# VectorE adds the experts' bias, the first chunk comes in two halves, register tables are loaded by eight, and all orders are rewritten

**Profile.** One profiled execution on the slowest core, in us unless ns is written; L12 is line 12 of the kernel. 1 busy time (PEld: TensorE's weight loads), 2 busy tenths in 40 slices (PEclk: granted clock), 3 DMA queues, 4 the chain that ended last, 5 costly groups with the idle time before them and its releaser, 6 DMA issues.

```text
span 281.1 us, 6861 instructions
## 1 busy us (share of the span) xinstructions
PE 265.3 (94%) x1982; PEld 230.6 (82%) x1982; DVE 221.2 (79%) x828; ACT 189.8 (68%) x441; POOL 156.0 (56%) x175
## 2 busy tenths in 40 slices
PE   8899999998999999999999979999988879899993
PEld 6576677676988899999999979998887558778893
DVE  3998987996886755546466669886989999999996
ACT  2785868243456585355654547599998979899981
POOL 3100777777777777777776665765165732503230
PEclk9999999999999999999999999999999999999999
DMA  6997111113542112243342974247236344612533
GB/s 201 315 406 250 47 51 57 49 54 89 153 125 69 57 50 67 78 110 100 98 114 78 292 216 124 82 127 247 78 109 149 71 189 132 164 37 75 184 119 112
DMA packets 31220, 36.02 MB, mean 128 GB/s; under 512 B 4792, under 2 KB 24386, under 8 KB 30928
## 3 DMA queue, kind: packets, MB, share of 16 engines
q1 hardware_dynamic: 26864, 27.13, 33.4%
q0 software_dynamic: 4320, 8.47, 8.9%
HBM read 22.97 MB, written 14.12 MB: 132 GB/s over the span
## 4 chain that ended last, share of the span: by engine, by line
PE 66%; DVE 17%; issue 5%; ACT 5%; DMA 3%; POOL 2%; SPq 1%; DVEq 0%; POOLq 0%; ACTq 0%
PE PS L580 17%; PE PS L588 8%; PE PS L551 5%; PE PS L532 4%; PE PS L510 4%; PE PS L666 3%; PE PS L516 3%; PE PS L677 3%; PE PS L524 3%; DMA XB<-yc_scratch 2%; PE PS L484 2%; PE PS L566 2%; PE PS L461 2%; DVE XA L1100 2%; POOL yc_scratch L2435 2%
## 5 line engine op out<-in xcount | busy, mean ns | idle before, releaser
L2435 POOL DMA_INDIRECT yc_scratch<-YS,XS x71 | 72.9, 1027 | 38.4 <-ACT YS L1968 22.5
L580 PE MATMUL PS<-XG,XT 128*128 128x128 f32 x568 | 71.3, 276 | 0.4 <-issue 0.4
L580 PEld LDWEIGHTS PS<-XG,XT 128*128 128x128 f32 x568 | 67.1, 192 | 1.0 <-issue 1.0
L2412 POOL DMA_INDIRECT xs_scratch<-XA,POS x32 | 31.6, 988 | 24.7 <-issue 24.7
L1317 DVE TENSOR_TENSOR HHE<-EP,PS 128x256 f32<-128x256 f32 x71 | 28.7, 416 | 20.0 <-ACT EP L1961 16.3
L588 PE MATMUL PS<-WE,HHE 128*128 x284 | 40.7, 278 | 3.1 <-DVE HHE L1317 2.9
L1961 ACT ACTIVATE EP<-PS 128x256 f32<-128x256 f32 x71 | 26.8, 386 | 20.3 <-PE PS L580 20.2
L588 PEld LDWEIGHTS PS<-WE,HHE 128*128 128x128 f32 x284 | 35.9, 192 | 5.3 <-issue 5.2
L1329 DVE COPY XT<-WE 128x512 f32 x71 | 30.0, 441 | 9.5 <-PE PS L580 7.0
L2412 POOL DMA_INDIRECT xs_scratch<-XB,POS x32 | 31.4, 982 | 9.7 <-issue 9.4
L1968 ACT ACTIVATE YS<-PS,XS 128x128 f32<-128x128 f32 x71 | 25.5, 369 | 11.5 <-PE PS L588 10.3
(11 more groups left out here) (222 smaller groups left out, 567.1 us busy)
## 6 DMA issues: line engine op xcount, KB each, us to landing
XS<-xs_scratch SPq DMA_DIRECT2D x71, 65.0 KB
XB<-yc_scratch SPq DMA_DIRECT2D x8, 512.0 KB, 4.6
WE<-in_we SPq DMA_DIRECT2D x1, 3072.0 KB, 14.6
X<-in_x SPq DMA_DIRECT2D x8, 256.0 KB, 5.2
out<-X SPq DMA_DIRECT2D x8, 256.0 KB, 2.2
S<-wf_scratch SPq DMA_DIRECT2D x7, 257.0 KB, 2.8
XB<-wf_scratch SPq DMA_DIRECT2D x6, 257.0 KB, 3.0
yc_scratch<-YS,XS POOLq DMA_INDIRECT x71, 2.6
```

Of the source, the lines that this page charges most:

```text
L580: m = e.matmul(PS[k][:, f * 128:(f + 1) * 128], WC[:, u % 4, f * 128:(f + 1) * 128], XG[:, g % 2, j * 128:(j + 1) * 128], start=True, stop ...
L2412: e.indirect_dma_start(out=xs, out_offset=bass.IndirectOffsetOnAxis(ap=POS[:, s, t:t + 1], axis=0), in_=T[:, t, :], in_offset=None, bounds ...
L2435: e.indirect_dma_start(out=yc, out_offset=bass.IndirectOffsetOnAxis(ap=XS[:, g % 4, j, 128:129].bitcast(U32), axis=0), in_=YS[:, u % 8, :] ...
```

**Starting point.**

| | us |
|---|---|
| median of three executions | 286.26 (285.66 to 288.36) |
| the profiled execution | 282.87 |
| its span (first to last instruction) | 281.1 |
| busy in the span: PE, DVE, ACT, POOL | 265.3, 221.2, 189.8, 156.0 |

**Computes.**

```
xn = layernorm(x)
f  = xn @ W.T + b;  s = softmax(f f^T + distance_bias) f          # per batch of 256
g  = silu( shared_ffn(xn) + sum over the top 2 of 8 experts of w_e * (silu(xn Wg_e) * (xn Wu_e)) Wd_e )
x  = x + s * g
xn = layernorm(x)
w  = xn @ Wqkv.T;  Pi = softmax over the 16 heads of normed w^2;  s = -(w*Pi)/(1+dots) @ Wout.T + bout
e  = argmax of a small net on each batch's last token             # one expert per batch
g  = silu( xn + 0.3 * (((gelu(xn W1_e + b1_e)) W2_e + b2_e) Wo + bo) )
x  = x + s * g
```

**Patch.**

- `add_bias` goes from POOL's list to DVE's; `expand` stays on POOL.
- Chunk 0 is loaded, normalised and turned in two halves (`load_half`, `stats_first`, `norm_first`, `turn_first`); `gate(0)` is two matmuls of 256 columns. The load of `WA` goes behind that of chunk 1. `WARM` goes from 32 to 18.
- `table` loads eight entries, once per eight units.
- `ends()` goes ahead of `fetch(0)`; ACT's first `down_e` waits for its landing.
- All lists get new orders, with other PSUM banks. What the prediction speaks of is shown, with several calls to a line.

```diff
-WARM = 32
+WARM = 18
...
-                EI[row:row + 1, u:u + nu[u // 4]], engines=(engine,), ...
+                EI[row:row + 1, u:u + 8], engines=(engine,), ...
...
-            load_x(0)
+            load_half(0)
             e.dma_start(C[:, 0:129], D["consts"][:, 0:129]).then_inc(d_id, 16)
-            e.dma_start(WA[:, :], D["wa"]).then_inc(d_wa, 16)
+            load_half(1)
             e.dma_start(WB[:, :], D["wb"]).then_inc(d_wb, 16)
             load_x(1)
+            e.dma_start(WA[:, :], D["wa"]).then_inc(d_wa, 16)
             load_x(2)
...   SP's list
             copy_w1()
+            ends()
             fetch(0)
...
             fetch(10)
-            ends()
...
             fetch(39)
+            load_w2()
             fetch(40)
...
             fetch(43)
-            store_b()
+            collect(0)
             fetch(44)
-            collect(0)
...
             fetch(47)
-            load_w2()
             fetch(48)
             collect(1)
+            collect(2)
             fetch(49)
...
             fetch(52)
-            collect(2)
...
             expert1(3)
+            expert1(4)
             collect(6)
             collect(7)
-            expert1(4)
...   PE's list, head
             warm(WARM)
+            turn_first(1)
             turn_in(0,4)
-            features(0,0) gate(0,5) gate(1,7) turn_in(1,1) up(0,3) features(1,5,s_sg,1) turn_in(2,1,s_xt,2)
+            features(0,3) gate(0,7) features(1,4) turn_in(1,6) gate(1,2) features(2,6) features(3,5) up(0,1) turn_in(2,3)
...   PE's list, into the softmaxes
-            scores(2,6) turn_m(0,7,s_sh,7) down(7,4) turn_m(1,2,s_experts,1) scores(3,1) mix(0,5)
+            down(7,5) turn_f(6,1,s_experts,1) turn_m(0,7,s_emax,2) turn_m(1,2) scores(2,4) scores(3,6) mix(0,3)
...   PE's list, into the units
-            mix(12,4) mix(13,3) turn_m(15,6) gate_up(0,1) gate_up(1,2,s_s,11)
+            scores(15,4) gate_up(0,1) mix(12,5) turn_m(14,4,s_emax,16) turn_m(15,3) mix(13,6) gate_up(1,4,s_shift,15)
...   DVE's list, head
-            stats0(0) norm0(0) stats0(1) stats0(2) norm0(1) norm0(2) stats0(3) features(0,0)
+            stats_first() stats0(0) norm_first() norm0(0) stats0(1) features(0,3) norm0(1) stats0(2) features(1,4) norm0(2) stats0(3)
...   DVE's list, first collected chunks
-            hidden(40,6) add_results(0) choose_w(44) hidden(41,0) choose_w(45) add_results(1) add_shared(0) hidden(42,6)
+            hidden(38,0) add_results(0) choose_w(44) add_shared(0) choose_w(45) hidden(39,3) hidden(40,6) choose_w(46) hidden(41,2) hidden(42,0) choose_w(47) add_results(1)
...   POOL's list
-            add_bias(0) ... add_bias(7)
...   DVE
+            def add_bias(c):
+                e.wait_ge(p_x1, c + 1)
+                e.wait_ge(d_bb[c % 2], 32 * (c // 2 + 1))
+                xn = four(XA, c).rearrange("p (b i) d -> p b i d", b=2)
+                e.tensor_tensor(xn, xn, BB[:, c % 2, :, :, :].broadcast_to([128, 2, 2, 128]), ALU.add).then_inc(s_xnb, 1)
```

More of the change, by code:

```diff
@@ L784, in _ @@
[L784 to L793 removed]
+            features(0, 3)
+            gate(0, 7)
+            features(1, 4)
+            turn_in(1, 6)
+            gate(1, 2)
+            features(2, 6)
+            features(3, 5)
+            up(0, 1)
+            turn_in(2, 3)
@@ new lines, in _ @@
+            up(1, 7, s_sg, 1)
+            features(4, 2)
+            features(5, 0)
+            turn_f(0, 4)
+            gate(2, 1, s_hh, 1)
+            gate(3, 5, s_f, 4)
+            turn_f(1, 2, s_f, 5)
+            down(0, 6)
+            turn_f(2, 0)
+            turn_in(3, 3)
+            up(2, 7)
+            gate(4, 1, s_sg, 3)
+            up(3, 2)
+            ranks(0, 6, s_sh, 1)
+            gate(5, 3)
+            features(6, 7, s_hh, 3)
+            up(4, 1, s_sg, 5)
+            features(7, 3, s_sg, 6)
@@ new lines, in _ @@
+            features(12, 3)
+            features(13, 7)
+            turn_in(7, 6, s_sg, 11)
+            gate(11, 5)
+            up(9, 0)
+            features(14, 2, s_hh, 9)
+            features(15, 7, s_f, 14)
+            gate(12, 6)
+            down(3, 2, s_f, 15)
+            turn_f(3, 7, s_f, 16)
+            gate(13, 1)
+            up(10, 7, s_ft, 4)
+            down(4, 0)
+            up(11, 6, s_sg, 13)
+            up(12, 4)
+            turn_f(4, 3)
+            ranks(1, 6, s_hh, 12)
@@ new lines, in _ @@
+            up(13, 7)
+            turn_f(5, 2)
+            down(5, 1, s_sg, 14)
+            gate(14, 4, s_hh, 13)
+            up(14, 6, s_places, 2)
+            down(6, 0, s_sh, 5)
+            gate(15, 1, s_sh, 6)
+            up(15, 3)
+            scores(0, 2, s_ft, 6)
+            unit_rows(1, s_sg, 16)
+            scores(1, 7)
+            down(7, 5)
+            turn_f(6, 1, s_experts, 1)
+            turn_m(0, 7, s_emax, 2)
+            turn_m(1, 2)
+            scores(2, 4)
+            scores(3, 6)
@@ L797, in _ @@
+            scores(9, 1)
             turn_m(8, 6)
[L798 to L813 removed]
@@ L1049, in _ @@
-            proj(7, 1)
-            turn_h(5, 2, s_h1, 11)
-            turn_h(6, 6)
+            mix(6, 0)
+            scores(10, 4)
+            turn_m(9, 6)
+            mix(7, 5)
+            turn_f(7, 4, s_emax, 11)
+            mix(8, 3, s_s, 6)
+            scores(11, 1)
+            turn_m(10, 2)
+            scores(12, 6, s_shift, 10)
+            mix(9, 0)
+            turn_m(11, 5, s_s, 8)
+            scores(13, 1)
+            mix(10, 4, s_ft, 8)
+            turn_x(0, 5, s_shift, 12)
@@ new lines, in _ @@
+            turn_m(12, 6)
+            mix(11, 2)
+            turn_x(1, 3)
+            scores(14, 7)
+            turn_m(13, 2, s_s, 12)
+            scores(15, 4)
+            gate_up(0, 1)
+            mix(12, 5)
+            turn_m(14, 4, s_emax, 16)
+            turn_m(15, 3)
+            mix(13, 6)
+            gate_up(1, 4, s_shift, 15)
+            gate_up(2, 7)
+            gate_up(3, 5, s_s, 13)
+            turn_x(2, 0)
+            gate_up(4, 2)
+            gate_up(5, 1, s_hhe, 1)
```

1845 lines of the change are left out of this document (893 added, 952 removed).

**Estimate beforehand.** PE's work plus its 15.8 us of idle time bound the kernel, DVE's and ACT's lists the tail. -0.8 - 0.95 - 0.3 - 1.9 - 0.3 + 0.8 + 0.3 + 0.1 = -3.05 gave 279.8 profiled, 283.2 median, range 279.8 to 288.2.

**Effect.** The edit saved 1.0% of the run time.

The changed kernel took 281.26 us (279.88 to 282.31, four executions), the kernel before 285.96 (285.24 to 288.36) beside it: a ratio of 0.990, 95% interval 0.985 to 0.995. The forecast was 283.2 with 279.8 to 288.2 around it. Against the kernel before's own profiled execution, which the sum was made for, the gain is smaller: span 281.1 before, 280.0 after, and 277.8 in the fastest of the four. The four differ in the mean clock that TensorE was granted: 0.991, 0.995, 0.992 and 1.000 go with 281.99, 280.54, 282.31 and 279.88 us.

A forecast was written before the change was run, and what follows sets the result against it.

The forecast's parts named there:

- the middle: From the first `mix` to the last `gate_up`: 2.5 us of the forecast gain of 3.05 lay here.
- the tail: From the last `gate_up` to the end: the bias adds, their waits and ACT's table load were to lose 1.2 us.
- the 3.4 us put on top for the median: Profiled execution 282.87, median of runs 286.26; the 3.4 between them was kept, turning 279.8 into 283.2.
- Head, -0.8: Kernel start: halved chunk 0 and later `WA` let the features begin at 7.0 in place of 7.87; -0.8 us.
- into the softmaxes, -0.95: Ahead of the first `mix`: other matmuls placed there cover PE's 0.97 wait for the first exponential; -0.95 us.
- First unit, -0.3: At 98.11 PE stood 0.38 for its register table; the new order partly covers this; -0.3 us.
- tables of eight, -0.3: Register tables on PE: nine of 18 loads of 0.33 us go; -0.3 us, ends -3.0 and +0.3.
- Collected chunks, -1.9: Hole at 160 to 170: earlier `load_w2` and later `add_results(1)` remove DVE's 3.45 wait and PE's 1.90; -1.9 us.
- stalls only move: Rival: holes at 160 and 69 us come back elsewhere, 286.1 us; chance 0.27 together with the late clock.
- The bias, +0.8 and +0.3 of waits: Tail: eight adds cost DVE +4.8, stretches under POOL's adds go, -4.0, net +0.8; waits for bias rows +0.3.
- The table load of ACT, +0.1: Last 20 us: one more ACT table load of 1.28 us, mostly in ACT's short gaps; +0.1 us.
- The rival of the late clock: Head: with 18 warm-ups the clock rises late, real work runs slow, +2.0, 285.2 us; 0.27 with moved stalls.

The follow-up runs named there:

- experiment 8: Changed kernel with 24 warm-up matmuls in place of 18: 282.40 us, ratio 0.990 to the kernel before.
- experiment 6: Changed kernel with the first chunk of x loaded whole in place of two halves, orders kept: 282.83 us, ratio 0.992 to the kernel before.
- experiment 10: Changed kernel with register tables of four again in place of eight, on PE, DVE and SP: 283.07 us, ratio 0.993 to the kernel before.
- Experiment 2: Changed kernel with `collect(2)` put back behind `fetch(52)`, no longer directly behind `collect(1)`: 280.92 us, ratio 0.988 to the kernel before.
- experiment 4: Kernel before with `load_w2` alone moved from behind `fetch(47)` to ahead of `fetch(40)`: 285.14 us, ratio 0.998 to the kernel before.
- experiment 5: Kernel before with only the eight bias adds moved from GpSimd's list to VectorE's: 285.78 us, ratio 1.001 to the kernel before.
- experiment 3: Changed kernel with the eight bias adds back on GpSimd in their old places: 284.25 us, ratio 0.9985 to the kernel before.

**Why the prediction was right, and where it was not.**

The time was in the range and 1.9 us below the forecast. That it came so near is partly luck, twice over. At full clock (the trace of experiment 8) the middle won 0.9 us where 2.5 were forecast, and the tail won 0.36 where 1.2 were to be lost: 1.6 too little and 1.6 too much. And what the half clock then cost was more than made up by the 3.4 us put on top for the median.

*Head, -0.8, and into the softmaxes, -0.95:* nearly right. First `mix` came 1.43 earlier: 0.97 of wait gone, as forecast, and 0.46 of head. Over more profiled executions it is the same: the old head has it at 69.50 and 70.59 (mean 70.0), the new one with 18 warm-ups six times between 67.65 and 69.86 (mean 68.6), where -1.75 was forecast. The reason given for the head is only half right. `turn_first` came at 5.80 as worked out, and `WA`, taken to end at 7.0, landed at 7.2. But the halves themselves gave nothing on PE (experiment 6). What PE gained must then lie in the orders and the place of the weights in the queue; no run takes these back one by one. That place has a price that the sum had not: in 5 of the 11 profiled executions with the new head PE waited for `WA`, 0.29 to 1.61 us.

*First unit, -0.3, and tables of eight, -0.3:* the first is right, PE no longer waits at the first unit (0.38 before). The second is wrong. It counted nine loads fewer as won, as if a load of eight cost what one of four does, with +0.3 as the worst end. A load of eight costs double (experiment 10), and in the profiled execution three waits for "issue" came to 0.94. Both terms together are +0.56 in place of -0.6.

*Collected chunks, -1.9:* the old hole went, a new one of 2.03 came, and 1.6 us of half clock behind it. This is the rival "stalls only move", at the place that it named, `fetch(49)` and its successors behind two collections. The step that failed is the sentence that those fetches "are needed at `turn_x(12)`, some five units on, so I expect them in time". It counted SP's queue and not the traffic: what came late was a scatter, landing after 4.59 us beside the collections, on which a fetch waited. Experiment 2 shows the cause and the size: with the collections apart there is no late fetch, and 2.0 us less between the marks. The one trace of experiment 4 has the same from the other side.

*The bias, +0.8 and +0.3 of waits:* the mechanism was right, the sign was not. The tail became 0.36 us shorter, and taking the swap back costs 2.6. The terms of the sum were nearly right for what they were worked out from, the old order: there the swap made the tail 1.34 us longer in the trace (experiment 5), though the time does not show it. In the new order POOL's adds cost more. The stretches are 5.4 us in place of 4.0, since two of them fall on pairs of large adds, and the rest are waits of DVE late in the tail (experiment 3). So a step priced on the old list was charged to a kernel that has another. The six operations that the prediction calls tiny were not all so: one of them is this add of 128 x 512, of 0.68 us elsewhere, in the kernel before.

```profile
241.44 1.04 DVE L1378 TENSOR_TENSOR X<-X,F 128x512 f32<-128x512 f32 x1
```

No wait for bias rows came; that +0.3 was 0.0. What the page "SBUF — State Buffer", section "Who interferes with whom", of the Trainium skill says on two-input operations beside GpSimd, these rows confirm: 1.69, 0.92 and 2.27 with both inputs in SBUF, while those that read PSUM keep their 0.41. The table load of ACT, +0.1, left nothing that could be seen.

*The rival of the late clock:* it is real, but not at its full price. The two half matmuls of `gate(0)` took 0.59 us in the changed kernel's first profile and 1.06 in the second. The change of pace was read too early: single warm-ups of the kernel before start 0.21 us apart up to 4.92, the start of the eighteenth, so that eighteen end before it and not just past it. Of the two marks that were to show the forecast wrong, one was met: the last `gate_up` came less than 2 us before 213.5, and the middle had indeed failed. The tail stayed under 68.5.

*The total.* For the profiled execution 279.8 was forecast, and 281.99 came; the one of the four at a clock of 1.000 took 279.88. For the median 3.4 us were put on top, the distance between that profile and a median of three. Those three were high: later sets have the kernel before at 284.66 to 285.76. On the changed kernel no such distance was to be seen. This, and not the mechanism, is why the median fell below 283.2 while the profiled execution lay above 279.8.

**What to carry to other kernels.**

Price a moved transfer by what runs beside it, and follow a scatter that a fetch waits on as well as the queue. When a swap between engines comes with a new order, cost it in the new order; the same swap was worth nothing in one and 2.4 us in the other. A hole on TensorE can cost most of its length again (2.03 us, and 1.6 of half clock behind it), so it is the first thing to close.

**What was not expected of the hardware.**

- Holes of the same length were followed by half clock in some executions and not in others. 2.03 and 2.07 us of idle time: the next sixteen matmuls took 3.13 and 2.86 us; 2.15 us of it (experiment 8): 1.95 us. Between the marks this is 143.93 against 142.31, 1.6 us. Of the ten holes of 1.90 to 2.79 us in the table six were followed by half clock, the shortest of 1.95; the longest that was not had 2.42. What decides between the two is open.
- In the head, matmuls ran at half rate while the clock was recorded as 1.00: four of the features took 1.25 us in experiments 2 and 6 and 0.70 in the first profile of the changed kernel, with the same 18 warm-ups. With 18, five of eight profiled executions had such slow matmuls; with 24 or 32, none of three. That the number of slow matmuls at the start differs between runs is what "TensorE: Matmul & The Clock Gate", section "What's actually happening", of the Trainium skill says; these runs show it. It cost less than the prediction allowed for: none of the changes to the warm-up could be told from 18 by their time.
- GpSimd's add is itself slowed by large adds on VectorE: 1.41 and 1.45 us in place of 1.18.
- Why the kernel before varies between 283.1 and 286.2 us even in executions at a recorded clock of 1.00 was not settled.
